# Linear attention, two LayerNorms and a gated expert block on eight cores: q,k,v and prefix products in column groups, a new order of tile 1's attention, packed constants

**Trace summary.** The page is one execution under the profiler, slowest core; times in us unless marked ns, Lnnn a source line. Parts: engine busy times, 40 slices in busy tenths (PEclk is TensorE's granted clock), DMA queues, the critical chain, the costliest instruction groups (busy, mean ns, idle before and its releaser), DMA issues.

```text
span 150.1 us, 2297 instructions; the slowest of 8 cores (146.8 to 150.1 us)
## 1 busy us (share of the span) xinstructions
PE 140.0 (93%) x860; PEld 118.1 (79%) x860; DVE 84.8 (56%) x204; ACT 68.3 (46%) x112; POOL 32.1 (21%) x36
## 2 busy tenths in 40 slices
PE   7499999999999989999999999999999999999940
PEld 7333775577789879998889989989989989989930
DVE  2015547452959998673547742377954544544492
ACT  5012656354885165555573544344344344344200
POOL 7000194995427910000000000001200000000031
PEclk9959985799999999999999999999999999999996
DMA  2999999200006999100000059992120000000004
GB/s 56 189 285 295 343 320 341 93 0 2 0 9 107 290 266 402 63 0 0 0 0 4 9 75 273 274 388 112 49 93 0 0 4 0 0 0 0 4 0 140
DMA packets 6762, 16.84 MB, mean 112 GB/s; under 512 B 960, under 2 KB 2624, under 8 KB 6752
## 3 DMA queue, kind: packets, MB, share of 16 engines
q1 hardware_dynamic: 6752, 16.70, 37.1%
HBM read 15.58 MB, written 1.11 MB: 111 GB/s over the span
## 4 chain that ended last, share of the span: by engine, by line
PE 80%; DMA 9%; DVE 5%; issue 2%; ACT 1%; DVEq 0%; SPq 0%
PE up_ps L650 29%; PE m L661 16%; PE acc L661 15%; PE up_ps L500 5%; DMA gates<-gate_dram 4%; DMA x_t<-xt 4%; PE m L500 2%; PE up_ps L578 1%; PE up_ps L579 1%; PE m L623 1%; DVE h_gelu L933 1%; PE acc L579 1%; DMA gate_dram<-gate_t 1%; DVE pre_ln L916 1%; PE m L601 1%
## 5 line engine op out<-in xcount | busy, mean ns | idle before, releaser
L925 DVE TENSOR_TENSOR h_lo<-h_gelu,h_hi 128x512 fp32r<-128x512 f32 x36 | 26.4, 736 | 20.3 <-ACT h_hi L420 20.2
L420 ACT ACTIVATE h_hi<-h_gelu 128x512 fp32r<-128x512 f32 x36 | 22.6, 629 | 29.0 <-DVE h_gelu L933 22.3
L933 DVE TENSOR_TENSOR h_gelu<-h_gelu,gates 128x512 f32<-128x512 f32 x32 | 23.9, 750 | 14.3 <-ACT h_gelu L409 13.9
L409 ACT ACTIVATE h_gelu<-up_ps 128x512 f32<-128x512 f32 x36 | 21.3, 594 | 19.5 <-PE up_ps L650 17.2
L650 PE MATMUL up_ps<-x1t_hi,up_hi 128*128 128x512 f32 x72 | 28.8, 400 | 0.0
L650 PE MATMUL up_ps<-x1t_hi,up_lo 128*128 128x512 f32 x72 | 28.5, 395 | 0.0
L329 POOL TENSOR_TENSOR ln_rstd<-ln_var_eps,mhalf 128x2 f32<-128x2 f32 (+1 forms) x9 | 6.7, 759 | 92.9 <-DVE ln_var_eps L809 92.8
L650 PE MATMUL up_ps<-x1t_lo,up_hi 128*128 128x512 f32 x72 | 22.3, 391 | 0.0
L661 PE MATMUL acc<-dn_hi,h_hi 128*128 128x256 f32 x72 | 20.5, 285 | 0.5 <-DVE h_lo L925 0.5
L661 PE MATMUL m<-dn_hi,h_lo 128*128 128x256 f32 x72 | 20.4, 283 | 0.0
L661 PE MATMUL m<-dn_lo,h_hi 128*128 128x256 f32 x72 | 20.4, 283 | 0.0
(11 more groups left out here) (144 smaller groups left out, 177.0 us busy)
## 6 DMA issues: line engine op xcount, KB each, us to landing
gates<-gate_dram SPq DMA_DIRECT2D x16, 512.0 KB, 10.1
gates<-up_t SPq DMA_DIRECT2D x5, 384.0 KB, 11.8
gates<-down_t SPq DMA_DIRECT2D x5, 384.0 KB, 12.5
x_tok<-xt_prefix SPq DMA_DIRECT2D x2, 512.0 KB, 7.2
out<-out_tok SPq DMA_DIRECT2D x3, 256.0 KB, 2.2
x_t<-xt SPq DMA_DIRECT2D x2, 256.0 KB, 5.4
x_t<-xt SPq DMA_DIRECT2D x1, 512.0 KB, 8.3
h_gelu<-up_t SPq DMA_DIRECT2D x1, 384.0 KB, 8.2
```

The costliest lines, as they stand in the source:

```text
L409: act.activation(h_gelu[:, u % NUP, :], up_ps[u % NUP][:, :], ACT.Gelu).then_inc(gelu_done, 1)
L420: act.activation(h_hi[:, u % RING, :], h_gelu[:, u % NUP, :], ACT.Copy).then_inc(hi_done, 1)
L925: dve.tensor_tensor(h_lo[:, u % RING, :], h_gelu[:, u % NUP, :], h_hi[:, u % RING, :].bitcast(F32), ALU.subtract).then_inc(lo_done, 1)
L933: dve.tensor_tensor(h_gelu[:, u % NUP, :], h_gelu[:, u % NUP, :], gates[:, r, :], ALU.mult)\
```

**Old kernel.**

| what | value |
|---|---|
| time, median of 3 runs | 154.96 us (152.5 to 155.34) |
| time of the profiled execution | 152.05 us |
| its span, slowest core (core 6) | 150.1 us |
| spans of all cores | 146.8 to 150.1 us |
| granted clock of core 6, mean | 0.957 |
| PE busy | 140.0 us (93%) |
| DVE busy | 84.8 us (56%) |
| ACT busy | 68.3 us (46%) |
| POOL busy | 32.1 us (21%) |

**Task.**

```python
def attn(ids, qkv_w, qkv_b, proj_w, proj_b):
    qkv = ids @ qkv_w.T + qkv_b                  # hs = 16, qkv_w is 48 x 256
    q, k, v = jnp.split(qkv, 3, axis=-1)
    wei = jnp.einsum('btd,bsd->bts', q, k)
    wei = jnp.where(tril, wei, jnp.float32(0.0))
    out_h = jnp.einsum('bts,bsd->btd', wei, v)
    out = jnp.tile(out_h, (1, 1, N_HEAD))
    return out @ proj_w.T + proj_b
def ffn(xt):                                     # 2 shared, 16 routed, top 4, width 128
    up_s = jnp.einsum('th,seh->tse', xt, shared_up)
    shared = jnp.einsum('tse,she->th', gelu(up_s), shared_down)
    probs = softmax(xt @ router_w.T)
    # gate = probs where among the top 4, else 0
    act = gelu(jnp.einsum('th,reh->tre', xt, routed_up)) * gate[:, :, None]
    return shared + jnp.einsum('tre,rhe->th', act, routed_down)
x = layernorm(x + attn(x))
x = layernorm(x + ffn(x))
```

**Modification.** The k, v and q weights are packed to 48 columns (48 instead of 80 rows of output). Two 128-token chunks are projected at a time into rows 0 to 47 and rows 64 to 111 of one PSUM bank, where the old product ran over 256 or 512 tokens into one group of rows. A prefix half is projected as four chunks into four groups of 32 rows, 128 columns wide, and turned to token-major with one transpose; the bias and the prefix flag are applied in one DVE operation. The prefix state products write all five state slots and accumulate in the same bank as tile 0's own. The output of attention is split into a part within the chunk and a part across chunks. Tile 1's token-major k and v, scores, mask, state products and within-part are placed among tile 0's LayerNorm and its transposes. The weights' flag, biases and weights come in one load, projection and router weights in another, and tile 1's load is in two parts. The second prefix half is loaded after the projection weights. ScalarE and GpSimd do the weight splits in another order, two low parts go to DVE. The arithmetic of the 36 units is the same. The diff is cut to its core.

```diff
-KV = QD + HS
+KV = 2 * HS
+BLOCK = 2 * QD
+NB = P // BLOCK
...
-WARM = (9, 4)
+WARM = (14, 3)
...
-        w_kvq = sb("w_kvq", [P, KH, 3 * QD])
-        b_kvq = sb("b_kvq", [3 * QD, 1])
+        kvq_sb = sb("kvq_sb", [P, KH * QKV + 3])
+        w_kvq = kvq_sb[:, 0:KH * QKV].rearrange("p (k m) -> p k m", k=KH)
+        b_kvq, b_pre, follows = (kvq_sb[:, KH * QKV + i:KH * QKV + i + 1] for i in range(3))
...
-        pre_kv_t = [lg_t[0:KV, :], pre_ln[0:KV, 2:4, :].rearrange("p c f -> p (c f)")]
-        follows = sb("follows", [HS, 1])
-        before = sb("before", [HS, NT, HS])
+        pre_kv_t = sb("pre_kv_t", [P, NT, P])
+        before = sb("before", [HS, HS])
         state = sb("state", [HS + 1, NCH, NQ, QD])
...
-        att = [(m0, m1, acc[1], up_ps[0], up_ps[1]), (up_ps[2], acc[0], up_ps[2], acc[1], acc[0])]
-        QKV_PS, SCORES, STATES, OUTS = 0, 1, 2, 3
+        att = [(m0, m1, up_ps[1], m2, acc[0], acc[1]), (up_ps[1], up_ps[0], up_ps[2], up_ps[2], acc[0], acc[1])]
+        QKV_PS, SCORES, TOKENS, STATES, OUTS = 0, 1, 2, 3, 4
+        pre_ps = (up_ps[0], up_ps[2])
+        wst_ps_bank = up_ps[1]
+        NST = NCH + 1
         sum_ps = (m0, m2)
-        x1t_banks = [(m1, acc[1]), (m0, m2)]
+        x1t_banks = [(m1, up_ps[1]), (m0, m2)]
+        BY_DVE = ((1, 1), (2, 1))
...
+        def x_block(p, h, c):
+            return x_t[:, p, c // NB, h, c % NB * P:(c % NB + 1) * P]
+        def block_rows(ps, g, a, b):
+            return ps[g * BLOCK + a:g * BLOCK + b, 0:HALF].rearrange("p (c t) -> p c t", c=NCH // NB)
+        def block_tokens(buf, g):
+            return buf.rearrange("p (c g t) -> p g c t", c=NCH // NB, g=NB)[:, g]
...
-            sp.dma_start(w_kvq[:, :, :], kvq_wt).then_inc(wqkv_in, 16)
-            for half, (a, b) in zip((xt0_in, xt_in[0]), PAIRS):
-                sp.dma_start(x_t[:, 0, :, a * P:b * P], xt[0][:, :, a * P:b * P]).then_inc(half, 16)
-            sp.dma_start(b_kvq[:, :], kvq_b).then_inc(b_in, 16)
-            for i in range(NT):
-                sp.dma_start(pre_t[:, i, :, :], xt_prefix[i]).then_inc(pre_in[i], 16)
-            sp.dma_start(w_proj, proj_wb).then_inc(proj_in, 16)
-            sp.dma_start(follows[:, :], has_prefix.partition_broadcast(HS)).then_inc(flag_in, 16)
-            sp.dma_start(x_t[:, 1, :, :], xt[1]).then_inc(xt_in[1], 16)
-            sp.dma_start(w_rout, router_t).then_inc(rout_in, 16)
+            sp.dma_start(kvq_sb[:, :], kvq).then_inc(kvq_in, 16)
+            for n, half in enumerate((xt0_in, xt_in[0])):
+                sp.dma_start(x_t[:, 0, n], xt[0, n]).then_inc(half, 16)
+            sp.dma_start(pre_t[:, 0, :, :], xt_prefix[0]).then_inc(pre_in[0], 16)
+            sp.dma_start(out_flat[:, 0:KH * (C + 1 + NRT)], proj_rout).then_inc(proj_in, 16)
+            sp.dma_start(pre_t[:, 1, :, :], xt_prefix[1]).then_inc(pre_in[1], 16)
+            for n in range(NB):
+                sp.dma_start(x_t[:, 1, n], xt[1, n]).then_inc(xt_in[1], 16)
...
-            parts = [(c, k) for c in range(NWC) for k in range(2)]
-            for c, k in parts[:3]:
-                split_low(c, k)
+            parts = [(c, k) for c in range(NWC) for k in range(2) if (c, k) not in BY_DVE]
             for a, b in PAIRS:
                 rstd(ln1, 0, a, b)
-            for c, k in parts[3:-2]:
+            for c, k in parts[:-3]:
                 split_low(c, k)
             for a, b in PAIRS:
                 rstd(ln1, 1, a, b)
-            for c, k in parts[-2:]:
+            for c, k in parts[-3:]:
                 split_low(c, k)
             for a, b in PAIRS:
                 rstd(ln2, 0, a, b)
...
-                act.activation(q_t[0:HS, :], att[p][QKV_PS][2 * QD:2 * QD + HS, :], ACT.Identity,
-                               bias=b_kvq[2 * QD:2 * QD + HS, 0:1]).then_inc(q_done, 1)
+                for g in range(NB):
+                    rows = slice(g * BLOCK + KV, g * BLOCK + QKV)
+                    act.activation(block_tokens(q_t[0:HS, :], g), block_rows(att[p][QKV_PS], g, KV, QKV), ACT.Identity,
+                                   bias=b_kvq[rows, :]).then_inc(q_done, 1)
...
-            def prefix_kv(i):
-                act.wait_ge(pre_kv_ps, i + 1)
-                act.activation(pre_kv_t[i], up_ps[i][0:KV, :], ACT.Identity, bias=b_kvq[0:KV, 0:1]).then_inc(pre_kv_t_done, 1)
+            def prefix_tok(i):
+                act.wait_ge(pre_tok_ps, i + 1)
+                act.activation(kv_pre[:, NCH * i:NCH * (i + 1), :],
+                               pre_ps[i][:, P:2 * P].rearrange("p (c f) -> p c f", c=NCH), ACT.Copy).then_inc(pre_kv_done, 1)
...
-            act.wait_ge(b_in, 16)
+            act.wait_ge(kvq_in, 16)
             front_q(0)
-            prefix_kv(0)
+            front_tok(0)
+            prefix_tok(0)
             act.wait_ge(consts, CONSTS)
-            act.wait_ge(rout_in, 16)
+            act.wait_ge(proj_in, 16)
             act.activation(rt_st[:, :, 0:NRT], w_rout, ACT.Copy).then_inc(rt_hi_done, 1)
-            prefix_kv(1)
+            prefix_tok(1)
             act.wait_ge(wst_ps, 1)
-            act.activation(w_st[:, :], up_ps[2][:, 0:C], ACT.Copy).then_inc(wst_hi_done, 1)
-            for k in range(2):
-                split(0, k)
-            for k in range(2):
-                split(1, k)
+            act.activation(w_st[:, :], wst_ps_bank[:, C:2 * C], ACT.Copy).then_inc(wst_hi_done, 1)
             for i in range(2):
                 front_o(0, i)
-            for k in range(2):
-                split(2, k)
-            split(3, 0)
+            split(0, 0)
             front_q(1)
             front_kv(1)
+            split(0, 1)
             front_tok(1)
+            split(1, 0)
             front_x1(0)
+            split(1, 1)
+            split(2, 0)
+            front_lgt(0)
+            split(2, 1)
+            split(3, 0)
+            front_exp(0)
+            for k in range(2):
+                act.wait_ge(w_split[IN_GELU][k], 1)
+            gelu(0, 0)
+            front_o(1, 0)
+            gelu(0, 1)
+            front_o(1, 1)
+            high(0, 0)
+            front_gate(0)
+            high(0, 1)
             split(3, 1)
-            front_lgt(0)
-            front_o(1, 0)
+            gelu(0, 2)
             split(4, 0)
-            front_exp(0)
-            act.wait_ge(w_split[IN_GELU], 2)
-            gelu(0, 0)
-            front_o(1, 1)
-            gelu(0, 1)
-            front_gate(0)
-            high(0, 0)
-            high(0, 1)
             split(4, 1)
-            for k in range(2):
-                split(5, k)
-            gelu(0, 2)
             gelu(0, 3)
+            split(5, 0)
+            split(5, 1)
...
-            def project(ps, x_part, width, cols=slice(0, T)):
+            def project(p, c):
                 for h in range(KH):
-                    mm = pe.matmul(ps[0:width, cols], w_kvq[:, h, 0:width], x_part[:, h, cols], start=h == 0, stop=h == KH - 1)
+                    for g in range(NB):
+                        mm = pe.matmul(att[p][QKV_PS][g * BLOCK:g * BLOCK + QKV, c * P:(c + 1) * P], w_kvq[:, h, 0:QKV],
+                                       x_block(p, h, c * NB + g), start=h == 0, stop=h == KH - 1)
                 return mm
             def front_qkv(p):
                 if p == 0:
-                    pe.wait_ge(wqkv_in, 16)
+                    pe.wait_ge(kvq_in, 16)
                     pe.wait_ge(xt0_in, 16)
-                    project(att[p][QKV_PS], x_t[:, p], 2 * QD + HS, slice(0, T // 2))
+                    project(p, 0)
                     pe.wait_ge(xt_in[p], 16)
-                    mm = project(att[p][QKV_PS], x_t[:, p], 2 * QD + HS, slice(T // 2, T))
                 else:
-                    pe.wait_ge(xt_in[p], 16)
+                    pe.wait_ge(xt_in[p], 32)
                     pe.wait_ge(wst_split, 2)
-                    mm = project(att[p][QKV_PS], x_t[:, p], 2 * QD + HS)
-                mm.then_inc(qkv_ps, 1)
-            def to_tokens(ps, kv):
+                    project(p, 0)
+                project(p, 1).then_inc(qkv_ps, 1)
+            def front_tok(p):
+                pe.wait_ge(kv_done, NB * (p + 1))
                 for c in range(NCH):
-                    mm = pe.transpose(ps[:, c * KV:(c + 1) * KV], kv[:, tokens[c]], ident[0:KV, 0:KV])
-                return mm
-            def front_tok(p):
-                pe.wait_ge(q_done, p + 1)
-                pe.wait_ge(kv_done, p + 1)
-                to_tokens(att[p][STATES], kv_t[:, :]).then_inc(tok_ps, 1)
+                    mm = pe.transpose(att[p][TOKENS][:, c * KV:(c + 1) * KV], kv_t[:, tokens[c]], ident[0:KV, 0:KV])
+                mm.then_inc(tok_ps, 1)
             def prefix_kv(i):
                 pe.wait_ge(pre_in[i], 16)
-                project(up_ps[i], pre_t[:, i], KV).then_inc(pre_kv_ps, 1)
+                for h in range(KH):
+                    for c in range(NCH):
```

(188 more changed lines are left out.)

59 lines of the change are left out of this document (34 added, 25 removed).

**Estimate beforehand.** TensorE was taken to bound the kernel: 6.3 us less front work, 1.5 back for latency, 1.5 less at tile 0's transposes, about 1 more for the router product; near 5.5 less, so 149.5 us, range 146.0 to 153.0.

**Effect.** The edit cost 2.4% of the run time.

The changed kernel took 157.18 us (median; 156.76 to 157.69), the kernel before 153.82 us in the same comparison. The ratio is 1.0243, with a 95% interval of 1.019 to 1.0296: slower by 2.4%; the interval leaves just open whether it is more than 2%. The ratio compares fast runs alone, so it is not the quotient of the two medians (1.0218), which hold slow ones too.

What follows compares the result with a forecast made beforehand.

Steps and rivals of the forecast that it cites:

- That the weight splits would be in time, though GpSimd starts them later: Expert weight splits: they start later on GpSimd, but two go to DVE, so they were expected in time; no cost given.
- That the router product ahead of the first expert unit costs about 1 us: Before the first expert unit: the router product now stands ahead and waits for the low parts, costing about 1 us.
- That column groups run side by side and shorten the products: Front products on TensorE: q, k, v halve (about 3.2 us less), prefix halves fall to about 0.8 us each (2.6 less).
- That the work shed from TensorE in the front comes off the time, near 5.5 us in the sum: TensorE's front: savings there shorten the whole kernel, near 5.5 us less after latency and router costs.
- the terms of the forecast ahead of it (1.5, 2.6 and 0.5 us less, 1.5 back): Before tile 1's q, k, v: savings on tile 0's q, k, v, prefix products and prefix transposes, less added latency.
- That 1.5 us come back at tile 0's transposes, once tile 1's products no longer stand between them: Tile 0's transposes: with tile 1's products moved from between them, about 1.5 us of the first high part's delay returns.
- The prediction's own case against itself: Front and units: no group overlap, TensorE idle at half clock, late split; about 156 us; slower by over 2%: 0.06.

**Why the prediction was wrong.**

The forecast was 149.5 us, a range of 146.0 to 153.0 and 6% for slower by over 2%. The kernel took 157.18 us, 2.4% above the kernel before.

**The main cause: the new order behind 32 us makes TensorE wait twice.** On every core TensorE waits 2.7 to 2.8 us for the router's gates and 2.1 to 2.4 us for the low part of an expert's hidden values (the second of the two parts into which they are split). Before, the first wait did not exist and the second was 0.5 us on seven cores and 0.9 us on one. Both come for the most part from where ScalarE's work was put. The copy of tile 1's first attention output stood behind the exp, a 1.28 us table load and the first gelu, and VectorE, which works in order, held the gate computation back for it by 2.5 us. The weight splits stood behind the gate copy, so GpSimd idled 8.0 to 8.4 us and was still subtracting at 57.3 us, while VectorE made the low part. With the copy alone moved ahead of the exp, the kernel took 154.59 us (ratio to the kernel before 1.0009 instead of 1.0243, 3.6 us of 154). With two splits moved ahead as well it took 151.99 us (0.987), faster than the kernel before. The two edits take back 3.7%, more than the whole loss, and the time from the first to the last expert product goes from 109.1 us back to 104.65 (105.0 before).

**That the weight splits would be in time, though GpSimd starts them later: wrong.** This was expected without following ScalarE's program. A unit's weights were there in time; what was late was GpSimd's backlog, and its harm was to VectorE. While GpSimd's subtraction of 128x768 ran, VectorE's low part of 128x512 took 2.29 us instead of 0.68. Earlier, GpSimd also held up a subtraction in the gate computation from 0.23 to 1.69 us.

**That the router product ahead of the first expert unit costs about 1 us: the step that failed outright.** It priced one wait of TensorE and not the chain behind it, from router product to gates. From its end to the gates before their transposes it was 6.25 us on the slowest core before (34.81 to 41.06) and is 9.4 us now (32.98 to 42.36), and TensorE has less work to lay over it, because tile 1's attention within the chunks was moved ahead. In place of about 1 us, the wait for the gates alone was 2.7 to 2.8 us.

**That column groups run side by side and shorten the products: right, but mis-sized.** The forecast took 5.8 us off products that summed to 10.7 us on the slowest core. Part of that core's time was half clock (granted 0.50 from 22 to 26 us, over tile 1's q, k, v of 3.43 us). On a core at full clock the four took 1.93, 1.92, 1.92 and 1.88 us, and the changed kernel's take 1.08, 0.65, 0.65 and 1.08 us at full clock: 4.2 us less. The slowest cores of the two kernels differ by 6.8 us (10.7 and 3.9); what goes beyond 4.2 is the clock. By the Trainium skill, page "TensorEngine Tiling (Array Packing)", section "Key Properties", different tiles of the array can load weights and multiply in parallel; the trace agrees: 1.08 us for 512 tokens in two groups at full clock, 1.88 us before in one.

**That the work shed from TensorE in the front comes off the time, near 5.5 us in the sum (its terms add to 5.3): wrong.** Put alone into the kernel before, the groups gave nothing: 154.47 us, ratio 1.0048. TensorE fell to half clock in the front: the granted clock was 0.60 to 0.84 from 18 to 32.5 us on seven cores, the attention pairs rose from 0.48 to 0.79 us on most, and the grouped q, k, v of tile 1 took 1.95 us on most, no less than the 1.88 us of the old form at full clock. With products that compute nothing put in, the first expert product came 1.35 us sooner (30.75 instead of 32.1 us), but the time did not move resolvably (ratio 0.999). How much of the missing gain is clock and how much is latency stays open.

The changed kernel shows both. TensorE reaches the first prefix half sooner and waits 1.3 to 3.1 us for its load on every core, where before two cores waited about 2 us and six did not; the product starts at 9.7 us (median of the cores) instead of 9.9. From 14 to 16 us the granted clock is 0.50 on six cores and 0.70 on a seventh, against 1.00 on all eight before. Tile 1's q, k, v start 1.05 us sooner than before. That start varies with the loads: in four further kernels with the same program up to there it is 1.6 to 3.05 us sooner, where the terms of the forecast ahead of it (1.5, 2.6 and 0.5 us less, 1.5 back) make 3.1. So a part of the gain is there by that point, and is lost again ahead of the first expert product. Even with the copy and the splits mended the kernel is 1.3% or 2 us faster than before and not 5.5.

**That 1.5 us come back at tile 0's transposes, once tile 1's products no longer stand between them: wrong.** The first high part starts at 29.54 instead of 31.15 us on the slowest cores, which is no more than tile 1's q, k, v start sooner. From the start of tile 1's q, k, v to the first expert product it is 9.85 us now and 7.0 before (medians). The router product and tile 1's attention within the chunks, moved into that stretch, are 2.2 us, and 0.8 us were shed from it, which would make 8.4; so it grew by another 1.5 us (an estimate from these medians). The mask between the halves of the normalisation looked like the cause. With the mask behind them the second half was ready 2.2 us sooner, and the first expert product only 0.4 us sooner (9.45 instead of 9.85 us after tile 1's q, k, v). TensorE's own order, tokens and scores ahead of the transposes, took its place.

**The prediction's own case against itself named some of the right things.** It was that the groups do not overlap, TensorE idles more and gets half clock, and a late split delays a unit, with about 156 us; slower by over 2% was given 6%. Idle time and half clock came, and a late split did its harm by way of VectorE. The reason given first was false, and the held-back gate computation, the larger part, was not in it, so that 156 lies close to 157.18 is in part luck. Half clock behind the waits was measured by itself: with products that compute nothing in the two waits the clock stayed at 1.00, the 36 products behind the second took 4.49 instead of 6.05 us, and the kernel took 156.13 us, ratio 1.0156. So about 1 us of the loss is clock, though the intervals of the two kernels overlap (1.0083 to 1.023 and 1.019 to 1.0296), and most of it is the waits.

**What to carry to other kernels.**

When work moves between stages, follow the programs of the helper engines too: each runs in order, and a small copy behind a table load or a long split can hold back a chain that has nothing to do with it. Price the latency chain (here router product, reductions, exp, gates, transposes) against the work left to lay over it, because moving work ahead takes away that cover. Taking products off TensorE paid nothing here where it left idle time and half clock behind. Look at the granted clock of the stretch before a saving is added up: a product read at half clock promises about twice what it gives at full clock.

**What the runs showed of the hardware.**

- Some of VectorE's operations wait until GpSimd's has ended. In the changed kernel (core 5), a subtraction of 128x64 took 1.69 us, and 0.23 us before. It ended 0.09 us after GpSimd's operation (35.15 + 1.83 = 36.98 us; 35.38 + 1.69 = 37.07 us):

```profile
35.15 1.83 POOL L341 TENSOR_TENSOR up_lo<-gates,up_hi 128x768 fp32r<-128x768 f32 x1 [1.08 <-ACT up_hi L369]
35.38 1.69 DVE L927 TENSOR_TENSOR shifted<-logits,lmax 128x64 f32<-128x64 f32 x1
```

By the Trainium skill, page "SBUF — State Buffer", section "SBUF: two separate sides", a VectorE instruction with two SBUF inputs and a GpSimd instruction that reads SBUF need the same pair of ports, and the one that starts first holds it for its whole instruction. The trace agrees in these rows. Not every operation is held: with the copy and two splits early (core 0), a reduction of 128x64 took its usual 0.22 us at 36.14 us, while GpSimd computed from 35.53 to 37.37 us.

- Two groups of 48 columns overlap in fp32: 16 products of 128 columns take 1.08 us at full clock and 1.95 us at half, the same 512 tokens in one group 1.88 and 3.67 us (tile 0's on cores 4 and 5 of the kernel before). Four groups of 32 columns take 0.65 and 1.08 us, against 1.92 us in one group at full clock. The narrower weights alone gain nothing: 48 columns in one group took 1.92 us, 80 columns 1.88.
- The granted clock is not always on record. Core 7 of the kernel with the groups alone shows 1.00 from 18 to 32.5 us, but its grouped product took 1.95 us and its attention pairs 0.79 us, the half-clock durations. Cores 4 and 5 of the kernel before show 1.00 from 6 to 10 us and 3.67 us for a product that takes 1.93 at full clock. Durations of a product that both kernels have are the surer sign.
- TensorE ran at half clock in the front of the kernel with groups alone though it was busy 13.0 to 14.5 of 14.5 us between 18 and 32.5 us.
